# A four-layer graph network on one core: the block sums of the relations ahead of the adding transfers

### What is the reference?

```python
def relation_layer(x, edge_index, edge_type, edge_weight, W_self, b_self, W_rel, b_rel, ...):
    src, dst = (edge_index[0], edge_index[1])
    xs = x[src]
    total_msg = jnp.zeros_like(xs)
    for r in range(4):
        w_r = jnp.where(edge_type == r, edge_weight, 0.0)
        total_msg = total_msg + (xs @ W_rel[r] + b_rel[r]) * w_r[:, None]
    agg = jax.ops.segment_sum(total_msg, dst, num_segments=n)
    deg = jax.ops.segment_sum(edge_weight, dst, num_segments=n)
    agg = agg / jnp.maximum(deg, 1.0)[:, None]
    h = x @ W_self + b_self + agg
    x1 = _layer_norm(x + h, ln1_g, ln1_b)
    ffn = jax.nn.gelu(x1 @ W_ffn1 + b_ffn1, approximate=False) @ W_ffn2 + b_ffn2
    return _layer_norm(x1 + ffn, ln2_g, ln2_b)

h = jnp.maximum(_layernorm(x), 0.0)
x = x + diffusion_layer(h, ...)          # three hops over a symmetric adjacency
h = jnp.maximum(_layernorm(x), 0.0)
x = x + relation_layer(h, ...)           # the change lies in here
h = jnp.maximum(_layernorm(x), 0.0)
x = x + gcn_layer(h, ...)
h = jnp.maximum(_layernorm(x), 0.0)
x = x + sage_layer(h, ...)
```

### Which lines change?

GpSimd's program in the relation layer is put in another order: `combine_rel(1)` and `combine_rel(2)` come before the third weight transfer (`add_weights(2)`) and the last count transfer, and wait for three of the four node sums where the old order waited for four; the fourth weight transfer and the two that fold the sum come between later sums. On VectorE the four block sums of the first weight matrix, made within q = 2, are made within q = 0 (the first of them) and q = 1 (the other three). The other matrices' sums stay in q = 3 and q = 4 and after.

```diff
--- before.py
+++ after.py
@@ -978,25 +978,25 @@
             add_weights(1)
             pool.wait_ge(cnt_add, 16)
             pool.dma_start(cnt_sum[:], wall[:, R, 2:4, :], accum_op=ALU.add).then_inc(cnt_add, 16)
+            pool.wait_ge(hop_ready, HOPS * NT)
+            pool.wait_ge(node_s_ready, 3)
+            combine_rel(1)
+            combine_rel(2)
             add_weights(2)
             pool.wait_ge(cnt_add, 32)
             pool.dma_start(cnt_sum[:, 0, :], cnt_sum[:, 1, :], accum_op=ALU.add).then_inc(cnt_add, 16)
-            pool.wait_ge(hop_ready, HOPS * NT)
-            pool.wait_ge(node_s_ready, SUMS)
-            add_weights(3)
-            combine_rel(1)
-            combine_rel(2)
-            pool.wait_ge(wgt_add, 16 * R)
-            pool.dma_start(wgt_sum[:, 0:2, :], wgt_sum[:, 2:4, :], accum_op=ALU.add).then_inc(wgt_add, 16)
             pool.wait_ge(msg_out, rel_step(0, STEPS))
             pool.dma_start(h[:], own_out[:], accum_op=ALU.add).then_inc(own_added, 16)
             combine_rel(3)
+            add_weights(3)
             combine_messages(0)
             combine_rel(4)
+            pool.wait_ge(wgt_add, 16 * R)
+            pool.dma_start(wgt_sum[:, 0:2, :], wgt_sum[:, 2:4, :], accum_op=ALU.add).then_inc(wgt_add, 16)
             combine_messages(1)
+            combine_messages(2)
             pool.wait_ge(wgt_add, 16 * (R + 1))
             pool.dma_start(wgt_sum[:, 0, :], wgt_sum[:, 1, :], accum_op=ALU.add).then_inc(wgt_add, 16)
-            combine_messages(2)
             combine_messages(3)
             pool.wait_ge(rows_loaded, 16 * 5)
             a11, a12, a21, a22 = (wf1[:, pair[k], f * N:(f + 1) * N] for f in range(2) for k in range(2))
@@ -1355,6 +1355,13 @@
                     ins = dve.tensor_tensor(s4, a12, s2, ALU.subtract)
                 ins.then_inc(agg_s_ready, 1)
 
+            def sum_within(q, n):
+
+                if q >= 3:
+                    sum_weights(q - 2, n)
+                elif q == (0 if n == 0 else 1):
+                    sum_weights(0, n)
+
             for q in range(RELS):
                 c11, c12, c21, c22 = (quarter(rel_out[q], i, j) for i in range(2) for j in range(2))
                 p16, p6, p74, p53 = rel_parts(q)
@@ -1366,25 +1373,21 @@
                 link(dve.tensor_tensor(bias_step, rel_bias[q][:, side[0]], rel_bias[q][:, side[1]], ALU.subtract))
                 if q >= AHEAD:
                     keep_right(q)
-                if q >= 2:
-                    sum_weights(q - 2, 0)
+                sum_within(q, 0)
                 dve.wait_ge(msg_ready, rel_made(q, P6))
                 dve.wait_ge(msg_out, rel_step(q, 1))
                 dve.tensor_tensor(c12, p6, c12, ALU.add).then_inc(msg_out, 1)
-                if q >= 2:
-                    sum_weights(q - 2, 1)
+                sum_within(q, 1)
                 dve.wait_ge(msg_ready, rel_made(q, P7))
                 dve.wait_ge(msg_out, rel_step(q, 2))
                 dve.tensor_tensor(c22, p74, c12, ALU.add).then_inc(msg_out, 1)
-                if q >= 2:
-                    sum_weights(q - 2, 2)
+                sum_within(q, 2)
                 dve.wait_ge(msg_ready, rel_made(q, P5))
                 dve.wait_ge(msg_out, rel_step(q, 3))
                 dve.tensor_tensor(c22, p53, c22, ALU.add).then_inc(msg_out, 1)
                 if q == RELS - 1:
                     dve.wait_ge(cnt_ready, 1)
-                if q >= 2:
-                    sum_weights(q - 2, 3)
+                sum_within(q, 3)
                 dve.wait_ge(msg_ready, rel_made(q, P2))
                 dve.tensor_tensor(c11, p16, left, ALU.add).then_inc(msg_out, 1)
                 dve.wait_ge(msg_ready, rel_made(q, P4))
```

### What does the profiler show before the change?

The page is one execution under the profiler, slowest core; times in us unless marked ns, Lnnn a source line. Parts: engine busy times, 40 slices in busy tenths (PEclk is TensorE's granted clock), DMA queues, the critical chain, the costliest instruction groups (busy, mean ns, idle before and its releaser), DMA issues.

```text
span 353.2 us, 4480 instructions
## 1 busy us (share of the span) xinstructions
PE 338.5 (96%) x1648; PEld 245.8 (70%) x1649; DVE 241.5 (68%) x430; ACT 87.5 (25%) x187; POOL 139.8 (40%) x118
## 2 busy tenths in 40 slices
PE   8999999999928999999999999999999999999996
PEld 4459887787816878888888888854585544474445
DVE  5899997988631799984079369886686555454543
ACT  3556663425100020000001123243332332103110
POOL 5000004651039399969701711093215232681120
PEclk9999999999976999999999999999999999999999
DMA  7200004699984800115400039943000000000003
GB/s 220 78 3 2 3 2 140 232 310 370 211 162 94 178 2 1 32 29 209 121 0 2 0 136 246 189 143 89 3 0 0 1 0 0 2 2 0 0 0 122
DMA packets 20072, 29.42 MB, mean 83 GB/s; under 512 B 2193, under 2 KB 11153, under 8 KB 19409
## 3 DMA queue, kind: packets, MB, share of 16 engines
q1 hardware_dynamic: 17936, 20.72, 20.5%
q0 software_dynamic: 1680, 8.13, 10.0%
q10 hardware_dynamic: 432, 0.26, 0.2%
HBM read 20.72 MB, written 1.05 MB: 62 GB/s over the span
## 4 chain that ended last, share of the span: by engine, by line
PE 82%; DVE 9%; issue 4%; ACT 2%; DMA 1%; POOL 1%; ACTq 0%; DVEq 0%
PE bank L1709 15%; PE bank L1953 14%; PE bank L1802 14%; PE bank L1842 7%; PE bank L1909 6%; PE bank L1993 4%; PE bank L605 4%; PE bank L578 4%; PE bank L1941 4%; PE bank L1649 3%; PE bank L602 3%; PE bank L594 2%; PE bank L1636 2%; DVE h L1286 1%; DVE stats L1240 1%
## 5 line engine op out<-in xcount | busy, mean ns | idle before, releaser
L1709 PE MATMUL bank<-slots,h_t 128*128 128x256 f32 x128 | 30.8, 387 | 0.0
L1802 PE MATMUL bank<-slots,wall 128*128 128x256 f32 x128 | 30.2, 380 | 0.0
L605 PE MATMUL bank<-slots 128*128 128x112 bf16 x256 | 27.8, 228 | 0.0
L1709 PEld LDWEIGHTS bank<-slots,h_t 128*128 128x128 f32 x128 | 24.4, 195 | 3.8 <-issue 0.3
L1081 ACT ACTIVATE columns<-mean_var,eps 128x1 f32<-128x1 f32 x16 | 4.7, 294 | 88.9 <-DVE mean_var L1241 88.8
L1802 PEld LDWEIGHTS bank<-slots,wall 128*128 128x128 f32 x128 | 24.2, 190 | 3.2
L602 PE MATMUL bank<-slots 128*128 128x140 bf16 x128 | 26.2, 242 | 0.0
L390 DVE TENSOR_TENSOR slots<-slots 128x1792 bf16<-128x1792 bf16 (+1 forms) x27 | 25.0, 980 | 0.0
L1709 PE MATMUL bank<-spare 128*128 128x256 f32 x64 | 17.0, 413 | 8.0 <-issue 8.0
L605 PEld LDWEIGHTS bank<-slots 128*128 128x128 bf16 x256 | 22.5, 103 | 2.7
L965 POOL TENSOR_TENSOR lo<-h,hi 128x512 fp32r<-128x512 f32 x3 | 3.8, 1284 | 50.8 <-DVE cnt_b L444 50.8
(11 more groups left out here) (299 smaller groups left out, 787.1 us busy)
## 6 DMA issues: line engine op xcount, KB each, us to landing
slots<-in_L_gnn_W_rel SPq DMA_DIRECT2D x4, 1024.0 KB, 12.1
wgt_sum<-wall POOLq DMA_DIRECT2D x4, 1024.0 KB, 8.7
spare<-in_L_gnn_W_ffn SPq DMA_DIRECT2D x1, 2048.0 KB, 8.0
slots<-in_L_gnn_W_ffn SPq DMA_DIRECT2D x1, 2048.0 KB, 8.9
slots<-in_L_gnn_Wr SPq DMA_DIRECT2D x8, 256.0 KB, 9.1
x<-in_x SPq DMA_DIRECT2D x4, 256.0 KB, 6.6
bias<-in_L_gnn_W SPq DMA_DIRECT2D x2, 512.0 KB, 6.5
slots<-in_L_gnn_W_self SPq DMA_DIRECT2D x1, 1024.0 KB, 5.4
```

Of the source, the lines that this page charges most:

```text
L605: ins = pe.matmul(place[:, :, 0:R, 0:WIDE].rearrange("p h r d -> p r h d"), low, wgt_hot[:, s, v, a, :, :, j], start=False, stop=False, sk ...
L1709: ins = pe.matmul(bank[:, m * HALF:(m + 1) * HALF], left[:, k, tile(m)], right[:, k, :], start=fresh and m == 0 and k == 0, stop=False, sk ...
L1802: ins = pe.matmul(into, left[:, k, tile(p)], right[:, k, :], start=(n in (0, 2, 3, 5) and r == 0 and k == 0), stop=False, skip_group_check ...
```

### What were the times without the change?

| | |
|---|---|
| median of three runs | 354.03 us |
| the profiled execution, its own time | 354.98 us |
| its span in the profile | 353.2 us |
| busy: TensorE, VectorE, GpSimd, ScalarE | 338.5, 241.5, 139.8, 87.5 us |
| share of TensorE in the chain that ended last | 82% |
| granted TensorE clock, mean of 97.30 to 99.40 us | 1.00 |
| granted TensorE clock, mean of 99.40 to 107.40 us | 0.66 |
| granted TensorE clock, mean of 107.40 to 113.30 us | 0.59 |
| granted TensorE clock, mean of 113.30 to 206.60 us | 1.00 |
| last adding transfer of the weights, issued | at 147.08 us |
| TensorE's product that reads the summed weights | at 168.56 us |
| adding transfer of a whole weight matrix, issue to landing | 8.7 us median |
| adding transfer of half of the sum, issue to landing | 4.4 us |

### Faster or slower?

Run time went down by 2.9%.

The changed kernel takes 345.0 us in the median of four runs (344.83 to 345.33), the kernel before beside it 354.41 us (354.02 to 358.12). The ratio is 0.9713, with a 95% interval of 0.9647 to 0.9779. The profiled execution took 344.83 us, its span is 342.9 us; before, these were 354.98 and 353.2 us. So the two profiles lie 10.15 us apart (10.3 us in span), the medians 9.4 us.

A forecast was written before the change was run, and what follows sets the result against it. The prediction took TensorE to bound the kernel, standing still once before relation 1. It summed 354.0 - 10.5 (gap and slow products) + 0.4 (new waits less the one lost) = 343.9 us, range 342.8 to 347.0.

The forecast's parts named there:

- The gap: TensorE's 7.95 us idle before relation 1's product at 107.39 us goes, as GpSimd's sums end near 98.2, ahead of 99.4.
- The clock: Behind the gap, eight matmuls took 3.75 us for 1.89 at full clock; the clock should stay up, a stretch of 2.5 us.
- New waits beside VectorE's sums: In relation 1, moved block sums between VectorE's additions make TensorE wait 0.5 to 1 us; relation 2 loses 0.54.
- The late weight transfers: Third starts near 105.5 us, fourth near 117, the last lands near 148; TensorE reads at about 158, so no cost.
- The fear: Late weight transfers, stretched by one another and the sums between, land at 170 us: about 358 us; slower given 0.03.
- The mis-sized term: The sum's starting point: 354.0 us for the kernel before, from which the gains were subtracted.
- The 10.5 us at stake: From the gap's start to 115.06 us, three products should take 5.2 us at full clock instead of 15.7.

### Why was the prediction right?

The change made the kernel 9.4 us faster because TensorE no longer stands still in front of relation 1. In the kernel before, GpSimd could issue a weight transfer only when the one before had landed, and the block sums of relation 1 stood behind that wait in its program; TensorE waited 8 us for them, and then made the first product and part of the second at a lowered clock. With GpSimd's new order alone, VectorE's as before, the kernel took 344.59 us, as fast as the whole change (345.0).

**The gap, forecast to go.** It went. The product that waited began at 107.39 us and now begins at 99.62, 7.77 us earlier. The sum it needs was forecast near 98.2 us and ended at 98.32.

**The clock, forecast to give back 2.5 us.** It gave 2.4: the next three products' starts cover 5.25 us for 7.67. Before, the granted clock was 0.66 in the gap's stretch and 0.59 in the 5.9 us behind it, and eight matmul instructions took 3.75 us where they take 1.89 at the upper level, so about the lower of the two levels, 1.2 for 2.4 GHz. The Trainium skill, "TensorE: Matmul & The Clock Gate", section "What's actually happening", gives the array's clock these two levels, the lower when it has been idle; the traces agree, with 3.75 against 1.89 us. That the standstill was the cause, and not what GpSimd and the transfers did meanwhile, is shown by the kernel before with its gap filled by 6.9 us of useless matmuls: clock 1.00 and 1.97 us for the first eight matmul instructions behind it, although GpSimd and the transfers were at work beside them still, and 352.49 us beside 354.43.

**New waits beside VectorE's sums, forecast at 0.5 to 1 us, less the 0.54 that goes.** They came to 0.21 and 0.48 us, 0.7 in all. Both come from the moved block sums, as forecast: with VectorE's old order and GpSimd's new one neither is there (one of 0.53 us stands in relation 2 instead), though the bias difference took 1.49 us there too. The prediction did not name what stands behind the 0.21: VectorE's operations with two SBUF operands stretched beside GpSimd, the bias difference from 0.42 to 1.49 us and the first block sum to 1.64 us, which takes 0.69 where GpSimd stands still. The Trainium skill, "GPSIMD Engine Reference", section "Specifications", says that GpSimd's SBUF interfaces are shared with VectorE and that they contend where a VectorE instruction has two SBUF inputs; the trace agrees, since the addition that takes one operand from PSUM kept its 0.68 us.

**The late weight transfers, forecast to be harmless.** They are: forecast at 105.5, 117 and landed at 148, they were issued at 106.66 and 117.92, and the last was issued at 144.37 and landed 3.2 us later, while TensorE reads at 158.32. The third came 1.2 us later than forecast mainly because two of the eight sums ahead of it took GpSimd 1.72 us and not 1.26, both while VectorE ran an operation with two SBUF operands. The fear that they would stretch each other until 170 us did not come true. But the prediction passed over what their new places do. With the block sums of relations 1 and 2 moved and the transfers in their old order the kernel took 350.48 us: the wait moved to relation 3, where TensorE stood 4.4 us and the clock fell again. So 5.9 of the 10 us hang on putting the transfers between later sums. The prediction weighed these places only as a risk and did not see that its sum needs them; the sum came out because the change makes both moves, and on this point that was luck.

**The total, forecast at 343.9 us, measured 345.0.** The mis-sized term is the starting point. The 10.5 us at stake, the gap and the slow products behind it, were read in a profile of an execution of 354.98 us, and were taken from a median of 354.03. From profiled execution to profiled execution the kernel won 10.15 us, where the sum said 10.1; between the medians it is 9.4. The kernel before varied with the landing of its transfers: with GpSimd's old order the fourth was issued anywhere from 102.58 to 104.22 us in four profiles, and TensorE waited on it. One of the four runs of the kernel before took 358.12 us; it has no profile, and what held it up stays open.

### What carries over to other kernels?

When an engine both issues chained transfers and computes, its program order turns each landing into a wait for every sum behind it: put the sums that the busiest engine needs next first, and each link of the chain where its forerunner has landed by itself. Follow the whole chain before calling the first move enough, since here the wait only moved one step on until the other links moved too. A standstill of TensorE can cost more than its length (8 us cost 10.4 here), and a gap read in one profile is subtracted from that profile's own time.

### What was not expected of the hardware?

- The f32 matmul of 128x256 of the program shows as two instructions of 0.216 us each: 34 became 68, 14.84 us, so the eight instructions of a product are four matmuls of the program.
- Idle times of 1.38 us and less left the granted clock at 1.00, while 4.43, 6.87 and 7.95 us brought it down, and each time the first eight matmul instructions behind took 3.75 us. The price was nearly the same for the shortest and the longest of these gaps: the two products behind the shorter took 5.77 us instead of 3.45 from first to last, so 2.3 us, and behind the longer 5.94 us (107.39 to 113.33), so 2.5.
- VectorE's bias difference, 128x256 f32 with both operands in SBUF, took 1.49 us beside GpSimd for 0.42 without; the 128x512 sum behind it took 1.64 for 0.69 (with VectorE's new order alone, when GpSimd stood still there). Both grew by about 1 us, though one is half the size of the other.
- The adding transfers of 1,024 KB within SBUF followed each other, each issued when the one before had landed, after 9.6, 11.5 and 8.8 us in the kernel before, from 74.00 us on, and after 8.4 and 7.2 us in the kernel with only the sums of relations 1 and 2 moved, from 106.09 us on. Beside the first ones the weights of relations 3 and 4 were being loaded (two transfers issued from 75.3 us, 17.4 us to landing); whether that is what slowed them was not tried.
